# Second expert layer written out, twelve halves of its up products ahead of the gates

**Profiler page.** The page is one execution under the profiler, slowest core; times in us unless marked ns, Lnnn a source line. Parts: engine busy times, 40 slices in busy tenths (PEclk is TensorE's granted clock), DMA queues, the critical chain, the costliest instruction groups (busy, mean ns, idle before and its releaser), DMA issues.

```text
span 1411.4 us, 20075 instructions
## 1 busy us (share of the span) xinstructions
PE 1365.8 (97%) x6259; PEld 786.0 (56%) x6259; DVE 1017.1 (72%) x1420; ACT 803.0 (57%) x1599; POOL 969.5 (69%) x562
## 2 busy tenths in 40 slices
PE   5989998889999999999999999999999999999998
PEld 3877776524455555555545555555555555556665
DVE  8976656598887677777777767677767675876555
ACT  3458887422566656666556665655665655554432
POOL 5001112342889999999999999899999999986110
PEclk9999999976999999999999999999999999999999
DMA  6640000310000200200020020002002000000011
GB/s 175 206 132 18 18 16 10 77 22 0 1 1 1 51 8 1 51 9 0 1 58 1 1 50 9 1 0 59 1 1 48 8 1 1 8 1 24 25 40 36
DMA packets 80537, 41.38 MB, mean 29 GB/s; under 512 B 64301, under 2 KB 72254, under 8 KB 80166
## 3 DMA queue, kind: packets, MB, share of 16 engines
q1 hardware_dynamic: 80454, 40.28, 11.4%
HBM read 26.53 MB, written 13.74 MB: 29 GB/s over the span
## 4 chain that ended last, share of the span: by engine, by line
PE 89%; DVE 6%; DMA 3%; ACT 1%; issue 1%; POOL 0%; SPq 0%; ACTq 0%; POOLq 0%; DVEq 0%
PE ps L1537 26%; PE ps L1524 15%; PE ps L1525 13%; PE ps L1484 9%; PE ps L1471 3%; DMA v_scratch<-v_stage 3%; DVE chunk_max L1054 2%; PE ps L1713 2%; PE ps L1344 2%; PE ps L1345 2%; PE ps L1346 2%; PE ps L1335 2%; PE ps L1333 2%; PE ps L1334 2%; PE ps L1699 1%; PE ps L1701 1%
## 5 line engine op out<-in xcount | busy, mean ns | idle before, releaser
L605 POOL TENSOR_TENSOR psums<-psums,probs 126x1024 f32<-126x1024 f32 (+1 forms) x392 | 821.4, 2095 | 66.0 <-ACT probs L811 11.0
L1054 DVE TENSOR_REDUCE chunk_max<-ps 128x2 f32<-128x1008 f32 (+1 forms) x416 | 473.3, 1182 | 154.2 <-PE ps L1484 153.8
L811 ACT ACTIVATE probs<-ps 126x512 f32<-126x512 f32 (+1 forms) x816 | 412.8, 623 | 270.0 <-PE ps L1525 261.9
L1537 PE MATMUL ps<-probs,v_mem 126*64 126x512 f32 (+1 forms) x1632 | 389.8, 598 | 0.0
L1524 PE MATMUL ps<-q_heads,ring 128*126 128x512 f32 (+1 forms) x816 | 334.2, 410 | 0.6
L1525 PE MATMUL ps<-q_low,ring 128*126 128x512 f32 (+1 forms) x816 | 321.3, 394 | 0.0
L1537 PEld LDWEIGHTS ps<-probs,v_mem 126*64 126x64 f32 (+1 forms) x1632 | 111.6, 136 | 173.4 <-issue 123.0
L1117 DVE TENSOR_TENSOR xn<-xn,probs 126x512 f32<-126x512 f32 x126 | 181.4, 1440 | 21.9 <-ACT probs L811 16.4
L1524 PEld LDWEIGHTS ps<-q_heads,ring 128*126 128x126 f32 (+1 forms) x816 | 151.2, 185 | 80.7 <-issue 44.1
L755 ACT CAST ring<-ps 64x252 fp32r<-64x252 f32 (+1 forms) x356 | 128.3, 360 | 117.3 <-PE ps L1471 114.2
L1484 PE MATMUL ps<-ring,q_heads 64*128 64x504 f32 (+1 forms) x416 | 163.7, 468 | 11.1 <-DVE chunk_max L1054 9.0
(11 more groups left out here) (227 smaller groups left out, 1410.9 us busy)
## 6 DMA issues: line engine op xcount, KB each, us to landing
v_scratch<-v_stage SPq DMA_DIRECT2D x51, 252.0 KB
v_mem<-v_scratch SPq DMA_DIRECT2D x8, 1606.5 KB
ctx_mem<-in_ctx_t SPq DMA_DIRECT2D x3, 803.2 KB, 8.3
vslot<-in_ctx_rows SPq DMA_DIRECT2D x51, 47.2 KB
pair_w<-in_f_pairs SPq DMA_DIRECT2D x17, 128.0 KB, 2.2
xn<-rden_scratch SPq DMA_DIRECT2D x14, 128.0 KB
pair_w<-in_f_pairs SPq DMA_DIRECT2D x17, 65.0 KB, 1.9
x_tok<-in_x SPq DMA_DIRECT2D x1, 512.0 KB, 4.2
```

The lines of the kernel that those rows point to most:

```text
L605: pool.tensor_tensor(sums[0:r, 0:width], sums[0:r, 0:width], probs[0:r, n % PROBS, 0:width], ALU.add).then_inc(c_sum, 1)
L811: act.activation(probs[0:r, n % PROBS, cols(half)], ps[0:r, score_bank(t, half), :], ACT.Exp, scale=float(HD) ** -0.5).then_inc(c_exped, 1)
L1054: dve.tensor_reduce(chunk_max[:, h % 2, i:i + 2, c], ps[:, banks[0]:banks[1] + 1, 0:group_tiles(c) * KT], AX, ALU.max).then_inc(c_reduced, 1)
L1537: ins = pe.matmul(ps[half * HD:(half + 1) * HD, B_ACC, :], v_tiles[0:r, h % 2, t, :], probs[0:r, n % PROBS, cols(half)], start=(t == 0), s ...
```

**Starting point.**

| what | before |
|---|---|
| median of 3 runs | 1416.0 us (1412.88 to 1417.68) |
| profiled execution's own time, its span | 1413.19 us, 1411.4 us |
| TensorE busy, share of the span | 1365.8 us, 97% |
| TensorE in the chain that ended last | 89% of the span |
| first up products of the layer, first spread of gates, last down product | 1309.87 us, 1324.39 us, 1407.04 us from the start |
| granted TensorE clock from 300 to 340 us, ahead of the first head; from 1340 to 1400 us | 0.50; 1.00 |
| silu of one half (L861, ScalarE), mean | 687 ns |
| join of one half (L1217, VectorE), mean | 750 ns |
| product by the gates of one half (L1224, VectorE), mean | 691 ns |

**Computes.**

```python
def _L1_ffn_ref(x, gw, gb, w1, b1, w3, b3, w2, b2, sw1, sb1, sw3, sb3, sw2, sb2):
    # 32 experts of 64 hidden features, 4 of them per token, and one shared expert of 128
    weights, indices = _gate(xf, gw, gb)    # softmax, 4 of 8 groups, then 4 experts
    cw = jnp.zeros((T, E), xf.dtype).at[jnp.arange(T)[:, None], indices].add(weights)

    def body(y, p):
        w1e, b1e, w3e, b3e, w2e, b2e, we = p
        h = jax.nn.silu(xf @ w1e + b1e) * (xf @ w3e + b3e)
        return (y + we[:, None] * (h @ w2e + b2e), None)
    y0 = jnp.zeros_like(xf)
    y, _ = jax.lax.scan(body, y0, (w1, b1, w3, b3, w2, b2, cw.T))
    z = jax.nn.silu(xf @ sw1 + sb1) * (xf @ sw3 + sb3) @ sw2 + sb2
    return (y + z).reshape(shape)

x = x + _L1_ffn_ref(_layernorm(x, axis=-1), ...)
```

**Modification.** The loops of the second expert layer are written out over the 34 halves, with all weights loaded at once into memory of their own. Ten halves' up products stand ahead of the transposes of the gates and two more behind them; for these twelve ScalarE also copies the linear way out of TensorE's memory. TensorE transposes the normed input twice, into two places; ScalarE and VectorE each read one of them. The untouched input goes into the output's sum by products with the identity. The exponential's table is loaded ahead of the gates. The filling matmuls in the layer and those before the first head are left out, except ten around the input's products.

```diff
+PAIRS1 = G1 + 1
+ITEMS = 2 * PAIRS1
+AHEAD_UP = 12
+HIDDEN1 = AHEAD_UP + 2
+W_SLOTS = 4
+LOADS = (0, 2, 5, 10, PAIRS1)
+UP_BANKS = ((0, 2), (1, 3), (4, 5))
+B_TURN, B_TURN_V, B_GATE, B_CHOICE, B_Y, B_GATING = 4, 0, 4, 4, 6, 3
...
+def up_set(k):
+    return k % 3 if k < 9 else (k - 9) % 2
+def up_before(k):
+    return max((n for n in range(k) if up_set(n) == up_set(k)), default=None)
...
+            for n in range(len(LOADS) - 1):
+                some = slice(LOADS[n], LOADS[n + 1])
+                sp.dma_start(pair_w[:, some, :], f1_pairs[some].rearrange("m p c -> p m c")).then_inc(g_load[n], 16)
+                if n == 0:
+                    for dst, src in ((gw[:, :], f1_gw), (gb[:, :], f1_gb), (sb2[:, :], f1_sb2)):
+                        sp.dma_start(dst, src).then_inc(in_f1, 16)
...
-            act.wait_ge(tr_act, 4)
-            act.wait_ge(tr_dve, 4)
-            act.copy(x_hi, xn_t[:, :]).then_inc(g_xs, 1)
-            for s in range(2):
-                w_hi(s, 16, None)
-            act.copy(spread1[0:2 * E1, :, :], spread_raw[0:2 * E1, :, :])
+            for m in range(2):
+                w_hi(m)
+            std_of(3)
+            act.activation(first_std[:, :], zero_col[:, :], ACT.Exp)
+            act.wait_ge(tr_psum, 7)
+            act.copy(x_hi[:, 0:HALF], ps[:, B_TURN, :]).then_inc(g_xhi, 1)
+            act.wait_ge(tr_psum, 8)
+            act.copy(xn_t[:, HALF:TOK], ps[:, B_TURN + 1, :]).then_inc(tr_act, 1)
+            act.copy(x_hi[:, HALF:TOK], ps[:, B_TURN + 1, :]).then_inc(g_xhi, 1)
+            for m in range(2, W_SLOTS):
+                w_hi(m)
             act.wait_ge(g_exp, 1)
             act.activation(gp, gp, ACT.Exp).then_inc(g_exp, 1)
-            turned(4, x3_t)
-            def act_item(m, s, half, m1, loads):
-                if half == 0:
-                    act.wait_ge(g_w[s], loads)
-                act.wait_ge(g_u[half], m1)
-                if not (isinstance(m, int) and m == 0):
-                    act.wait_ge(g_h[half], m)
-                act.activation(silu[:, half, :], ps[:, half, :], ACT.Silu,
-                               bias=pair_w[:, s, 3 * P:3 * P + 1]).then_inc(g_silu[half], 1)
-            for half in range(2):
-                act_item(0, 0, half, 1, 16)
-            w_hi(0, 32, 1)
-            act.wait_ge(g_cwt, 1)
-            act.copy(halves(cw_parts[0:E1, :]), ps[0:E1, 1:4:2, :]).then_inc(g_cwtsb, 1)
-            act.wait_ge(g_cwtsb, 1)
-            act.copy(cw_parts[2 * E1:3 * E1, :], f32(cw_parts[0:E1, :])).then_inc(g_cwtsb, 1)
-            def act_pairs(i, last):
-                m = [act.snap(2 * i + n) for n in (1, 2, 3)]
-                loads = [act.snap(16 * i + n) for n in (16, 32, 48)]
-                for n in range(2):
+            def silu_of(k):
+                m = k // 2
+                act.wait_ge(g_u, k + 1)
+                if k >= HIDDEN1:
+                    act.wait_ge(g_y, k - HIDDEN1 + 1)
+                act.activation(hidden1[:, k % HIDDEN1, :], ps[:, UP_BANKS[up_set(k)][0], :], ACT.Silu,
+                               bias=pair_w[:, m, 3 * P:3 * P + 1]).then_inc(g_silu, 1)
+            def gates_out(half):
+                for part in (0, 2):
+                    act.copy(cw_parts[part * E1:(part + 1) * E1, cols(half)],
+                             ps[0:E1, B_CHOICE + half, :]).then_inc(g_cwtsb, 1)
+            for k in range(ITEMS):
+                silu_of(k)
+                if k < AHEAD_UP:
+                    act.copy(gate_way[:, k, :], ps[:, UP_BANKS[up_set(k)][1], :]).then_inc(g_out, 1)
+                if k == AHEAD_UP - 3:
+                    act.wait_ge(g_cwt, 1)
                     for half in range(2):
-                        act_item(m[n], 1 - n, half, m[n + 1], loads[n])
-                    if not last:
-                        w_hi(1 - n, loads[n + 1], m[n + 1])
-            with act.Fori(0, G1 // 2 - 1) as i:
-                act_pairs(i, False)
-            act_pairs(G1 // 2 - 1, True)
+                        gates_out(half)
+                if k % 2 and k // 2 + W_SLOTS < PAIRS1:
+                    w_hi(k // 2 + W_SLOTS)
...
-            turned(3, xn_t)
+            dve.wait_ge(tr_psum, 7)
+            dve.tensor_copy(xn_t[:, 0:HALF], ps[:, B_TURN_V, :]).then_inc(tr_dve, 1)
+            for half in range(2):
+                dve.wait_ge(g_xhi, half + 1)
+                dve.tensor_tensor(x_lo[:, cols(half)], ps[:, B_TURN_V + half, :], f32(x_hi[:, cols(half)]),
+                                  ALU.subtract).then_inc(g_xlo, 1)
...
-            turned(4, x3_t)
...
-            for half in range(2):
-                gated(0, 0, half, 1, shared=True)
...
+            def joined(k):
+                m, slot = k // 2, hidden1[:, k % HIDDEN1, :]
+                if k < AHEAD_UP:
+                    dve.wait_ge(g_out, k + 1)
+                    way, done = gate_way[:, k, :], g_early
+                else:
+                    dve.wait_ge(g_silu, k + 1)
+                    way, done = ps[:, UP_BANKS[up_set(k)][1], :], g_late
+                dve.scalar_tensor_tensor(out=slot, in0=way, scalar=pair_w[:, m, 3 * P + 1:3 * P + 2], in1=slot,
+                                         op0=ALU.add, op1=ALU.mult).then_inc(done, 1)
+            def weighted(j):
+                k = j + 2
+                slot = hidden1[:, k % HIDDEN1, :]
+                if k < AHEAD_UP:
+                    dve.wait_ge(g_early, k + 1)
+                else:
+                    dve.wait_ge(g_late, k - AHEAD_UP + 1)
+                dve.wait_ge(g_gate, j + 1)
+                dve.tensor_tensor(slot, ps[:, B_GATE + j % 2, :], slot, ALU.mult).then_inc(g_hg, 1)
+            for k in range(2):
+                joined(k)
             for half in range(2):
-                dve.wait_ge(g_y[half], G1 + 1)
-                dve.scalar_tensor_tensor(out=x3_t[:, cols(half)], in0=ps[:, 6 + half, :], scalar=sb2[:, :],
-                                         in1=x3_t[:, cols(half)], op0=ALU.add, op1=ALU.add).then_inc(g_fin[half], 1)
+                dve.wait_ge(g_cwtsb, 2 * half + 2)
+                dve.tensor_tensor(cw_parts[E1:2 * E1, cols(half)], ps[0:E1, B_CHOICE + half, :],
+                                  f32(cw_parts[0:E1, cols(half)]), ALU.subtract).then_inc(g_spread_ready, 1)
+            for k in range(2, 4):
+                joined(k)
+            for j in range(ITEMS - 2):
+                weighted(j)
+                if j + 4 < AHEAD_UP:
+                    joined(j + 4)
+                if j + AHEAD_UP < ITEMS:
+                    joined(j + AHEAD_UP)
+            for half in range(2):
+                dve.wait_ge(g_y, ITEMS - 1 + half)
+                dve.tensor_scalar(x3_t[:, cols(half)], ps[:, B_Y + half, :], sb2[:, :], None, ALU.add).then_inc(g_fin[half], 1)
...
-                if step >= GROUPS_H * STEPS - 6:
-                    pe.wait_ge(c_kfull, AHEAD)
-                    idle(1, FIRST_KP)
-            idle(5, FIRST_KP)
             pe.wait_ge(c_qlo, 4)
             pe.wait_ge(ring_rows, 2 * AHEAD + 1)
             row_shift(0, B_AUX)
-            idle(3, FIRST_KP)
+            pe.wait_ge(c_kfull, AHEAD)
...
-                            idle(3, B_KEYS)
...
-            warm(11, 2)
+            warm(5, 2)
+            pe.wait_ge(c_x, 3)
+            for t in range(TT):
+                pe.matmul(ps[:, B_Y + t // 4, tile_cols(t % 4)], x_tok[:, t, :], ident[:, :], start=(t % 4 == 0), stop=False,
+                          skip_group_check=True)
+            warm(5, 2)
             for t in range(TT):
                 pe.wait_ge(ln_out, 3 * TT + t + 1)
-                ins = pe.transpose(ps[:, 6 + t // 4, tile_cols(t % 4)], xn[:, t, :], ident[:, :])
+                for bank in (B_TURN, B_TURN_V):
+                    ins = pe.transpose(ps[:, bank + t // 4, tile_cols(t % 4)], xn[:, t, :], ident[:, :])
                 if t % 4 == 3:
                     ins.then_inc(tr_psum, 1)
-                warm(1, 2, HD)
-            warm(1, 2)
-            turned(3)
             pe.wait_ge(in_f1, 16 * 5)
             for t in range(TT):
-                o = ps[:, 0, t * E1:(t + 1) * E1]
-                ins = pe.matmul(o, xn_t[:, tile_cols(t)], gw[:, :], start=True, stop=True)
+                if t == 0:
+                    pe.wait_ge(tr_dve, 4)
+                if t == TT // 2:
+                    pe.wait_ge(tr_act, 4)
+                ins = pe.matmul(ps[:, B_GATING, t * E1:(t + 1) * E1], xn_t[:, tile_cols(t)], gw[:, :], start=True, stop=True)
             ins.then_inc(g_logits, 1)
-            turn(4, x_tok)
-            def up(m, s, half, m1, shared=False):
-                pe.wait_ge(g_wlo, m1)
-                if not shared:
-                    pe.wait_ge(g_h[half], m)
...
+            def up(k):
+                m, half = divmod(k, 2)
+                pe.wait_ge(g_wlo, m + 1)
+                if m == 0:
+                    pe.wait_ge(g_xlo, half + 1)
+                if k == 1:
```

(174 more changed lines are left out.)

**Predicted.** TensorE was taken to bound the second expert layer once the gates are there; moving up products ahead gives 11 us less in the profile (1400 instead of 1411), minus some 2 us for the clock, leaving 9: 1407 us, range 1401 to 1413.

**Effect.** New time over old: 0.9893, so faster.

The changed kernel takes 1399.83 us (median of 4 runs, 1399.33 to 1402.38), the kernel before 1415.57 us (4 runs, 1412.88 to 1417.68): 0.9893 of the time, 95% interval 0.9873 to 0.9914, so 12 to 18 us faster. The profiled execution took 1399.33 us, its span is 1397.5 us, 13.9 us shorter than the span before and within that interval. In later runs the kernel before took 1412.75 us (22 runs) and 1412.36 us (18 runs), so the gain is more likely 12 to 14 us than 16.

What follows compares the result with a forecast made beforehand.

Steps and rivals of the forecast that it cites:

- up products moved out of the part that TensorE limits: Second expert layer: nine more halves' up products, 9 x 1.39 = 12.5 us, move ahead of the gates, where TensorE fills or waits.
- the sum behind the transposes: Gates' transposes to end: 6 us, 22 halves at 2.5 us, ten at 1.1 us, end as before; profile 1400, not 1411.
- Silu, join and weighting: Halves of the second expert layer: these three take 2.1 us in a row and still fit under 2.5 us.
- the brake of the early halves: Ahead of the gates: ScalarE needs 1.48 us a half against TensorE's 1.39, so the gates' transposes start some 3 us later.
- The gates' own chain: Ahead of the gates' transposes: the gates come about 2 us earlier, which is then slack.
- two microseconds lost: Whole kernel: falls of the clock at the first head and at TensorE's waits together take some 2 us off the gain.
- half clock at the first head: Before the first head: without filling matmuls the first block likely starts at half clock; no gain to 2 us lost.
- TensorE's waits for ScalarE: Second expert layer: these waits bring a fall of the clock like the 0.71 seen in 1320 to 1330.
- The feared way to a slower kernel: Early halves: clock drops to half and stays, twelve halves' ups take 2.8 us each, not 1.5; about 1422 us; slower 0.07.
- 9 us: Whole kernel: the gain that remains of 11 us in the profile after some 2 us off for the clock.

**Why the prediction came out too small.**

**Main cause, as forecast: up products moved out of the part that TensorE limits.** Behind the gates' transposes the kernel before had 31 halves' up products to do, the changed one has 24; the span behind the transposes went from 90.38 to 76.55 us, 13.83 of the 13.9 us by which the profiled span became shorter. Of this, seven halves at 1.39 us are 9.7 us; two down products of the shared expert that now stand behind the transposes take 1.7 us back; the wait of 2.3 us for the first spread of the gates is covered by products; and 2.8 us are the half clock that followed that wait in the profiled execution before (the same stretch was 2.83 us shorter when the wait was filled with five filling matmuls, though the time of the kernel before fell by at most 1.8 us with them). These sum to 13.1 us. Cut at the first spread instead, hardly anything is left over: from there to the end it took 87.01 us before, 84.17 us with that wait filled, and 71.59 us in the changed kernel, and the last step, 12.58 us, is nine halves' ups at 1.4 us. That the moved products are what counts was shown by moving them back: with six halves ahead instead of twelve, and the wait for the gates filled with nine filling matmuls, the stretch behind the transposes grew by 8.29 us (6 x 1.38), the transposes came 3.4 us sooner after the gating products, and the kernel took 1405.2 us (the kernel before 1412.36 us in the same round).

**The direction and the form of the sum behind the transposes held.** 22 halves with ups were forecast behind the first spread at 2.5 us each; 21 steps took 52.22 us, 2.49 each. Ten halves without ups were forecast at 1.1 us each; six steps took 1.105 each. Some 6 us were put between the transposes' start and the steady part; it took 6.3 us (1320.95 to 1327.23). Silu, join and weighting were to hide under 2.5 us, and did except at the end, where TensorE waited once, 1.07 us, for the last of the weightings.

**The step that failed: ScalarE was taken for the brake of the early halves, at 1.48 us a half from 1311 on, so that the gates' transposes would start some 3 us later than at 1321.02.** They started at 1320.95. ScalarE took 1.22 us a half, since the listed times of a silu (0.69 us) and the copy behind it (0.58 us) overlap by about 0.1 us at each change: silu, copy and next silu started at 1309.84, 1310.43 and 1310.89, a pair in 1.05 us. A cast in every second half brings that to about 1.2, which is less than TensorE's 1.39 for its six products, so ScalarE was no brake: from the eighth half on its silus started as TensorE ended the products, and it ended its ninth copy at 1320.80, level with TensorE's tenth half. This is the larger part of what was missed, 3.3 us to the transposes: 1.2 us by the earlier first silu (1309.84 instead of 1311), 2.1 us by the pace over eight halves. It could have been read in the trace before, where two silus of 687 ns each stood in one row of 1.27 us, so that they overlapped by 0.10 us. The Trainium skill, page "ScalarE: Activation LUTs", section "What ACT_TABLE_LOAD costs", says that activations in a row overlap by about 93 ns; that row agrees, and the changes between silu and copy above show about the same, 0.10 and 0.12 us.

**The gates' own chain was rightly taken as slack, and came sooner than forecast.** Without the turning of the input and the shared expert's join in it, and with the exponential's table loaded ahead, the gates were ready at 1317.48 instead of 1320.84, 3.4 us earlier where about 2 had been forecast; TensorE came for them 3.4 us later still. Stretching that chain by 3.2 us on VectorE left the kernel at 1400.6 us.

**The second miss is the clock: two microseconds lost were forecast, for half clock at the first head and behind TensorE's waits for ScalarE, and none were.** In the layer the clock was 1.00 in 1310 to 1380; the waits for ScalarE that were feared came to one of about 0.3 us on TensorE, near 1311. The feared way to a slower kernel, the early halves at half clock with 2.8 us for each one's ups, did not come either: they took 1.4 us. At the first head the clock did fall, to 0.56 from 0.78 in 340 to 350, and the filling matmuls that were gone paid for it: 10.20 us from the last row-maximum operation to the first product with the values, 10.45 before.

So 9 us, with 3.3 us for ScalarE's pace and 2 us for the clock, make 14.3; the span showed 13.9. The forecast of 1407 us erred by 7 us, some 5 by these two terms. The rest is the luck of which execution was profiled: the one of the kernel before ran 2.8 us under the median from which the forecast was counted (1413.19 against 1416.0), the one of the changed kernel only 0.5 us under its own. So 1399.83 us lies just under the forecast's lower end of 1401 us.

**What to carry to other kernels.**

Where one engine limits a phase, count how much of its work stands behind the last thing that it must wait for, and move independent work ahead of that point until its own work, not the wait, sets when it arrives; past that point (here between six and twelve halves) the chain that it waited for is slack. To size the helper engine that frees the memory for this, take the distance between starts of neighbouring instructions from the timeline, not the sum of their listed times. A filling matmul that does not fit into the wait costs its own length: 20 of them held the gates' transposes up by 4.7 us, nine by nothing. Measure one before setting the count.

**What the runs showed of the hardware that was not expected.**

- A filling matmul of 256 columns in 32-bit floats stands as two records and takes 0.43 to 0.46 us at the full clock (40 records in 8.90 us, 10 in 2.32); five of them fill a wait of 2.3 us.
- The clock fell in another place as well: in 1290 to 1310, on the way from the heads' projection to the gating products, it was below 1.00 in three of the eight profiled executions, those of the two runs of the kernel before with fillers added (0.78 to 0.88 in 1295 to 1305) and of the changed kernel with the longer gates' chain (0.83 in 1290 to 1300). The edits of these three stand behind that stretch; what set the fall off is not shown. Those three took 15.5 to 15.7 us for this stretch, the other five 14.0 to 14.3. A single profile can thus be off by 1.2 to 1.7 us without an edit in the stretch that it shows.
- The cost of a wait by way of the clock did not grow with its length: a wait of 2.3 us in the kernel before went with 2.8 us at half clock, one of 4.75 us with six halves ahead with 1.4 us.
